# A vision tower with experts: the patch weights transposed ahead of the first pixels

### What is the reference?

```python
def _patchify(x):
    x = x.reshape(Bx, C, H // P, P, W // P, P)
    x = x.transpose(0, 2, 4, 1, 3, 5)
    return x.reshape(Bx, H // P * (W // P), D_PATCH)
patches = _patchify(x)                                  # (32, 64, 1024)
h = jnp.einsum('bld,td->blt', patches, w) + b           # w: (192, 1024)
...
h = h + attention(layernorm(h))
h = h + top_2_of_32_experts(layernorm(h))
```

### What does the change do?

On TensorE the weight transposes now stand ahead of the transposes of the first pixel tile, and the first product stands ahead of the transposes of the second tile. ScalarE and VectorE copy the transposed weights ahead of the first pixels, and ScalarE sorts the second pixel tile only after its copy of the first.

```diff
@@ ScalarE
             sort_pixels(0)
-            sort_pixels(1)
 
             def turn_patch_weights(q):
                 ...
+            turn_patch_weights(0)
+            turn_patch_weights(2)
             for hf in range(2):
                 for g in range(GROUPS):
                     ...
                     if n == 0:
-                        turn_patch_weights(0)
-                        turn_patch_weights(2)
+                        sort_pixels(1)
                     if n + 2 < 2 * GROUPS:
                         sort_pixels(n + 2)
@@ TensorE
             pe.wait_ge(sem("ident_in"), 16)
-            pixels(0)
             pe.wait_ge(sem("tokw_in"), 16)
             for q in range(4):
                 ...
                 ins.then_inc(sem("tokw_t"), 1)
-            for n in range(2 * GROUPS):
+            pixels(0)
+            embed(0)
+            pixels(1)
+            for n in range(1, 2 * GROUPS):
@@ VectorE
+            for q in (1, 3):
+                dve.wait_ge(sem("tokw_t"), q + 1)
+                dve.tensor_copy(tokwT[:, 2 * q:2 * q + 2, :], ...).then_inc(sem("tokwV"), 1)
             for hf in range(2):
                 for g in range(GROUPS):
                     ...
-                    if n == 0:
-                        for q in (1, 3):
-                            dve.wait_ge(sem("tokw_t"), q + 1)
-                            dve.tensor_copy(tokwT[:, 2 * q:2 * q + 2, :], ...).then_inc(sem("tokwV"), 1)
```

More of the change, by code:

```diff
@@ L1289, in norm1_stats @@
                     dve.tensor_scalar(ve1[:, n - 7:n + 1], mv[:, n - 7:n + 1, 1], EPS, None, ALU.add).then_inc(sem("ve1"), 1)
+            for q in (1, 3):
+                dve.wait_ge(sem("tokw_t"), q + 1)
+                dve.tensor_copy(tokwT[:, 2 * q:2 * q + 2, :], PS[:, q, 0:2 * D].rearrange("p (g n) -> p g n", g=2)).then_inc(sem("tokwV"), 1)
             for hf in range(2):
@@ L1300, in _ @@
                         sink_parts()
-                    if n == 0:
-                        for q in (1, 3):
-                            dve.wait_ge(sem("tokw_t"), q + 1)
-                            dve.tensor_copy(tokwT[:, 2 * q:2 * q + 2, :], PS[:, q, 0:2 * D].rearrange("p (g n) -> p g n", g=2)).then_inc(sem("tokwV"), 1)
                     if n == 2:
```

### What did one profiled run look like?

One profiled execution on the slowest core, in us unless ns is written; L12 is line 12 of the kernel. 1 busy time (PEld: TensorE's weight loads), 2 busy tenths in 40 slices (PEclk: granted clock), 3 DMA queues, 4 the chain that ended last, 5 costly groups with the idle time before them and its releaser, 6 DMA issues.

```text
span 531.2 us, 11376 instructions
## 1 busy us (share of the span) xinstructions
PE 481.9 (91%) x3913; PEld 417.3 (79%) x3914; DVE 218.2 (41%) x727; ACT 231.2 (44%) x555; POOL 140.2 (26%) x260
## 2 busy tenths in 40 slices
PE   2998987999999998789999999999999999999930
PEld 2987985778787776676677999888899999999920
DVE  5433634787887888720211212112122222222217
ACT  3743624666666654122222333333444444444414
POOL 0000101366676676800201311222221111111110
PEclk9999998999999999879999999999999999999975
DMA  7832793000000000179434666567878999899238
GB/s 246 294 120 85 270 382 120 2 12 22 32 32 22 22 31 26 60 210 280 151 109 150 186 204 201 172 224 207 265 219 251 285 289 272 259 257 309 94 102 275
DMA packets 66474, 89.64 MB, mean 169 GB/s; under 512 B 21750, under 2 KB 35936, under 8 KB 66422
## 3 DMA queue, kind: packets, MB, share of 16 engines
q1 hardware_dynamic: 62278, 80.68, 50.7%
q0 software_dynamic: 3792, 7.42, 4.1%
q10 hardware_dynamic: 352, 0.88, 0.6%
HBM read 70.41 MB, written 18.55 MB: 167 GB/s over the span
## 4 chain that ended last, share of the span: by engine, by line
PE 70%; DVE 4%; DMA 3%; issue 3%; POOL 2%; ACT 0%; POOLq 0%; DVEq 0%; SPq 0%; ACTq 0%
PE PS L1173 28%; PE PS L1163 14%; PE PS L1182 4%; PE PS L789 4%; PE PS L1192 3%; PE PS L964 3%; PE PS L1152 2%; PE PS L980 2%; PE PS L792 2%; PE PS L919 2%; PE PS L933 2%; PE PS L900 2%; DMA results<-arena 1%; DMA W<-results 1%; DMA slots<-row,slu 1%
## 5 line engine op out<-in xcount | busy, mean ns | idle before, releaser
L1173 PE MATMUL PS<-arena,W 128*128 128x128 f32 (+12 forms) x1024 | 163.6, 308 | 0.0
L1173 PEld LDWEIGHTS PS<-arena,W 128*128 128x128 f32 x1024 | 140.1, 191 | 17.3 <-issue 9.6
L772 ACT ACTIVATE arena<-PS,b12s 128x128 f32<-128x128 f32 (+12 forms) x128 | 50.9, 398 | 149.2 <-PE PS L1173 149.2
L589 POOL DMA_INDIRECT results<-arena x48 | 45.8, 954 | 239.5 <-DVE arena L1654 135.8
L1163 PE MATMUL PS<-arena,W 96*128 96x128 f32 (+12 forms) x512 | 77.4, 304 | 0.5 <-DVE arena L1639 0.5
L1163 PEld LDWEIGHTS PS<-arena,W 96*128 96x128 f32 x512 | 69.6, 191 | 5.1 <-issue 0.7
L767 ACT ACTIVATE arena<-PS,b12s 128x128 f32<-128x128 f32 (+12 forms) x128 | 50.9, 398 | 26.5 <-PE PS L1163 19.1
L1645 DVE COPY arena<-PS 64x128 f32<-64x128 f32 (+12 forms) x32 | 10.6, 330 | 112.6 <-PE PS L1182 112.6
L835 PE MATMUL PS<-tokwT,arena 128*128 128x192 f32 x256 | 44.3, 327 | 0.9 <-issue 0.5
L835 PEld LDWEIGHTS PS<-tokwT,arena 128*128 128x128 f32 x256 | 41.2, 190 | 1.4 <-issue 0.8
L1654 DVE COPY arena<-PS 128x192 f32<-128x192 f32 (+1 forms) x32 | 14.1, 439 | 67.1 <-PE PS L1192 67.1
(11 more groups left out here) (259 smaller groups left out, 690.5 us busy)
## 6 DMA issues: line engine op xcount, KB each, us to landing
W<-in_L_ffn_W_dram SPq DMA_DIRECT2D x32, 1024.0 KB, 7.8
W<-in_L_ffn_W_dram SPq DMA_DIRECT2D x32, 384.0 KB, 4.1
slots<-pad SPq DMA_DIRECT2D x1, 9312.0 KB, 29.7
arena<-in_x_dram SPq DMA_DIRECT2D x16, 512.0 KB, 4.3
W<-in_L_ffn_W_dram SPq DMA_DIRECT2D x32, 128.0 KB
W<-results SPq DMA_DIRECT2D x3, 768.0 KB, 6.1
arena<-slots SPq DMA_DIRECT2D x10, 194.0 KB, 2.5
arena<-slots SPq DMA_DIRECT2D x19, 97.0 KB, 4.7
```

What stands on the lines that cost most here:

```text
L589: pool.indirect_dma_start(out=results, out_offset=bass.IndirectOffsetOnAxis(ap=xs[k % 4][0:rows, c, D:D + 1].bitcast(u32), axis=0), in_=yb ...
L772: act.activation(h2b[:, m, 0:W], PS[:, L2_BANKS[m], 0:W], ACT.Gelu, bias=b12s[:, 4 + m, k:k + 1]).then_inc(sem("g2"), 1)
L1173: ins = pe.matmul(PS[:, L2_BANKS[m], 0:W], W2[slot][:, q, m * P:(m + 1) * P], h1b[:, q, 0:W], start=(q == 0), stop=(q == 3))
```

### How long did it take before?

| | |
|---|---|
| time, median of 3 runs | 533.56 us (532.93 to 537.29) |
| profiled execution, its time | 533.0 us |
| profiled execution, its span | 531.2 us |
| TensorE busy | 481.9 us, 91% |
| weight loads busy (overlap TensorE) | 417.3 us, 79% |
| VectorE busy | 218.2 us, 41% |
| ScalarE busy | 231.2 us, 44% |
| GpSimd busy | 140.2 us, 26% |
| granted TensorE clock, mean | 0.969 of full speed |

### What did the forecast say?

In the first 20 us TensorE first waits for pixels, then is itself the bound from the second tile on. 1.8 us won at the first product, mostly given back a round later: 533.56 - 0.5 = 533.1 us, range 531.8 to 534.8.

### What happened to the run time?

New time over old: 1.0042, so close to no change.

The changed kernel takes 537.12 us (533.21 to 541.03, 22 executions) against 534.29 us of the kernel before (532.04 to 538.02, 22 executions). The ratio is 1.0042 with a 95% interval of 1.0021 to 1.0062: slower by 1.1 to 3.3 us. The forecast was 533.1 us, half a microsecond faster, with a range up to 534.8 us.

A forecast was written before the change was run, and what follows sets the result against it.

The forecast's parts named there:

- The weights move into idle time, at a slower pace, in about 3.1 us: TensorE's start: 16 weight transposes (2.45 us) move into the idle 7.3 to 9.6 us, take 3.1 us, end at 10.4.
- The first pixels' transposes take 1.0 us behind them: TensorE, after the weight transposes: eight transposes of the first pixel tile take 1.0 us, ending at 11.4 us.
- The first product starts at 12.7 us instead of 14.54 us: TensorE's first patch product: two copies (1.08 us) end at 12.6 us, so it starts at about 12.7: 1.8 us won.
- The first product takes 2.6 us, to 15.3 us: TensorE's first patch product: runs 2.6 us from 12.7 to 15.3 us, ahead of the second tile's transposes.
- The second tile's transposes and copies are then exposed and give back most of the gain; the second product starts at 17.5 us: Between the first two products: transposes end at 16.2 us, copies near 17.5; second product at about 17.5 instead of 18.01.
- The strongest way to the other side: TensorE's early pace stays slow for weights and pixels: first product near 14.8 us, second near 19.6, 1.6 us later; 535.1 us.
- Half a microsecond faster, range up to 534.8 us: Whole kernel: 533.1 us, range 531.8 to 534.8; chances 0.02 faster by over 1%, 0.96 within 1%, 0.02 slower by over 1%.

### Why was the prediction wrong?

The main cause of the slowdown that the runs show is the pace of TensorE at the start: it still worked at 1.2 GHz when the first product came. In every trace it begins at that clock and goes to 2.4 GHz some microseconds later. In the profiled execution of the changed kernel it transposed the weights and the first pixels, stood idle for 1.2 us while they were copied, and then ran the 16 matmuls of the first product at half pace, in 5.46 us instead of 2.77 us. The second product started at 21.00 us instead of 18.01 us, and the stage of the patches ended at 80.38 us instead of 77.32 us.

Point by point:

- *The weights move into idle time, at a slower pace, in about 3.1 us.* Right in kind: they started at 7.28 us and took 2.8 us. But the 2.45 us that they took before was no full pace to start from: most of it was at half pace already (367 ns each until 13.2 us), and at full clock the same 16 transposes take 1.5 us.
- *The first pixels' transposes take 1.0 us behind them.* Wrong: 1.92 us, since the clock was still down.
- *The first product starts at 12.7 us instead of 14.54 us.* Near, at 13.00 us, but partly by luck: the pixels' transposes began 0.5 us earlier than forecast and took 0.9 us longer.
- *The first product takes 2.6 us, to 15.3 us.* **This is the step that failed.** The slow pace was taken for a cost of the very first instructions and not carried on to the product, without a reason given. It ran at half pace, and the next transposes began only at 18.25 us.
- *The second tile's transposes and copies are then exposed and give back most of the gain; the second product starts at 17.5 us.* The mechanism was right and its size too, wherever the clock is up: from the first product's start to the second's it is 4.8 us in the forecast, and 4.99 us in the second trace of the changed kernel (second product at 17.64 us). In the first trace it was 8.00 us.
- *The strongest way to the other side is a longer slow pace, 535.1 us.* The direction was right. It priced the slow pace for weights and pixels only and left the product at 2.6 us. Its sum also has a slip: twice 2.45 us from 7.3 us on ends at 12.2 us, not 11.6 us, which gives a second product at 20.2 us and about 535.8 us.
- *Half a microsecond faster, range up to 534.8 us.* The median was 2.3 us above that range, whose upper end lay below the forecast's own strongest rival.

What shows it. When TensorE was kept busy from 1.15 us on with products that nobody reads, both orders were at full clock before the first pixels: the second products then started at 16.87 us (new order) and 16.34 us (old order), 0.5 us apart instead of 3.0. The changed kernel took 533.00 us with these products and 537.47 us without them in the same set of measurements, 0.9969 (0.9929 to 1.0008) and 1.0016 (0.9977 to 1.0055) of the kernel before. A slow product by contention of the memories is excluded: in a second trace of the changed kernel the same product, at nearly the same time, took 2.84 us.

Why the clock was late in that execution is in part argued. The idle gap is the likely reason. When the kernel before was given an idle gap of 1.27 us after its first 1.9 us of work, its clock rose at about 16.3 us instead of 13.4 and 14.0 us. Counted from TensorE's first instruction, that is 7.0 us, and in the changed kernel's first trace it was 11.9 us; in the traces where TensorE hadn't stood idle for more than 0.3 us ahead of the rise it took 3.8 to 6.4 us. But in the second trace of the changed kernel the clock rose during the very same gap, after the same work: the transposes before it took 421 ns each, at half pace, and the product behind it ran at full pace. So a gap doesn't always put the rise off, and the instant of the rise also differs by itself. The time of the kernel with the added gap, 539.42 us, or 1.0122 (1.0045 to 1.0199), is from four executions and is no measure of this, as the traced one took 533.87 us.

That second trace also bounds the claim. In it the stage ended at 77.01 us, earlier than in either trace of the kernel before (77.32 and 77.54 us). So the change wins or loses by execution: about 0.3 to 0.5 us won when the clock is up in time, about 3 us lost in the one trace where it wasn't. The two traced executions took 534.9 and 539.39 us, below and above their medians of 537.47 and 537.12 us. How often each case happens the runs don't tell, and the second measurement gave a smaller loss, 1.0016 (0.9977 to 1.0055). That the stage's 3.06 us lie so near the 2.83 us between the first two medians is therefore no proof.

What of the change costs and what pays: with the weights first alone (second tile still transposed ahead of the first product, which fills the gap with useful work) the kernel took 532.82 us, 0.9964 (0.9924 to 1.0004), and the second product started at 16.72 us. With the product first alone it took 539.39 us, 1.0070 (1.0032 to 1.0108), with the stage's end only 1.13 us later in its trace. The rest of that loss is unexplained, and it is as large as that of the whole change; part of the changed kernel's loss may have the same unknown cause.

Not settled: the time from the stage's end to the end of the kernel was 453.9 and 455.6 us in the two traces of the kernel before, 456.5 and 456.1 us in those of the changed one, and 451.8 to 463.4 us over the experiments (the last in an execution of 540.85 us). The stretch at half clock soon after the stage lasted 3.4 and 6.8 us in the traces of the kernel before, 6.8 and 10.3 us in those of the changed one, and there was none in the kernel with the added gap, whose profiled execution had a span of 531.2 us, that of the kernel before, though its stage ended 2.05 us later. The mean granted clock of an execution, which reads full speed at the start and so shows only this later part, was 0.963 on average in the changed kernel (22 executions) and 0.967 in the kernel before (26 executions of the first set of experiments). By an estimate from these two, the changed kernel had some 4 us more at half clock, worth up to 2 us. Whether the change acts on that later part was not tested. It doesn't account for the changed kernel's gain by the products from 1.15 us on: the mean granted clock was 0.963 with them and 0.962 without them.

### What carries over to other kernels?

Work moved to the front of a kernel is done before TensorE's clock has risen. In one execution the first product ran at half pace there and the stage lost 3 us, where 0.5 us of gain was forecast. So find in the durations where the clock rises, and price everything up to there at the slow pace, products as well as transposes. An idle gap of 1.2 us ahead of the rise is a risk, though not a certain cost; after the rise it cost nothing in the matmuls behind it. When work is moved, look whether each piece has something behind it that is ready. Where a change moves half a microsecond and the clock's rise differs by execution, take two traces before a cause is named.

### What was not expected of the hardware?

- The instant of the rise differs between executions with the same work. Counted from TensorE's first instruction it took 3.8 and 4.5 us (kernel before), 4.1 us (changed kernel with six transposes that nobody reads put into the gap), 5.0 us (product first alone) and 6.4 us (weights first alone, which had one gap of 0.3 us in it). In the changed kernel's first trace it came 6.1 us after the gap and 11.9 us after the first instruction; in its second, during the gap, 4.5 to 5.7 us after the first instruction.
- Transposes raise the clock. In the kernel before it rose between 13.2 and 13.6 us, when TensorE had done nothing but float32 transposes; with the added gap likewise at about 16.3 us, ahead of the first product at 16.58 us. The Trainium skill, "TensorE: Matmul & The Clock Gate", section "Part 4: PE-mode transpose", says that the full clock doesn't engage for transpose mode; behind these float32 transposes it did (the trace lists them as MATMUL and doesn't show their mode), and where page and measurement differ, the measurement decides.
- Products of a constant tile of ones in bfloat16 raised it too: started at 1.15 us, they were at full pace by 7.3 us in one kernel and by about 6 us in the other.
